# Second layer of a perceiver stack: first features through four banks, features made earlier, square root ahead of exponentials, two offsets moved

**Trace summary.** One profiled execution on the slowest core, in us unless ns is written; L12 is line 12 of the kernel. 1 busy time (PEld: TensorE's weight loads), 2 busy tenths in 40 slices (PEclk: granted clock), 3 DMA queues, 4 the chain that ended last, 5 costly groups with the idle time before them and its releaser, 6 DMA issues.

```text
span 3149.6 us, 70662 instructions
## 1 busy us (share of the span) xinstructions
PE 2851.0 (91%) x27313; PEld 1833.8 (58%) x27313; DVE 1733.2 (55%) x5660; ACT 1316.0 (42%) x3568; POOL 682.2 (22%) x1519
## 2 busy tenths in 40 slices
PE   8999987877889987998679997879999999999898
PEld 7888874555457765566456774534444444444465
DVE  5777766665246666757846665843333333333544
ACT  4655553432258862237538884411111121121221
POOL 2444440000047750004205662100000000000000
PEclk9999999998999997988769998989999999999999
DMA  5111110000011210031001113030000000000000
GB/s 130 48 48 45 47 36 2 2 2 2 4 47 46 48 41 3 5 108 57 6 22 52 40 33 139 2 132 1 1 1 1 1 1 1 1 1 1 1 1 14
DMA packets 125908, 92.25 MB, mean 29 GB/s; under 512 B 41027, under 2 KB 122566, under 8 KB 124230
## 3 DMA queue, kind: packets, MB, share of 16 engines
q1 hardware_dynamic: 125574, 87.74, 9.8%
HBM read 84.02 MB, written 3.67 MB: 28 GB/s over the span
## 4 chain that ended last, share of the span: by engine, by line
PE 53%; DVE 7%; issue 5%; POOL 4%; ACT 2%; DVEq 2%; POOLq 1%; ACTq 0%
PE banks L3306 24%; POOL probs L1208 3%; PE banks L918 2%; PE banks L3722 2%; PE banks L3713 2%; PE banks L3711 2%; PE banks L1650 2%; PE banks L899 1%; POOLq L1209 1%; PE banks L927 1%; PE banks L3367 1%; PE banks L886 1%; PE banks L1888 1%; PE banks L3361 1%; PE banks L1879 1%
## 5 line engine op out<-in xcount | busy, mean ns | idle before, releaser
L1008 ACT ACTIVATE probs<-probs,nbias 128x257 f32<-128x257 f32 x512 | 254.8, 507 | 0.1
L1208 POOL TENSOR_SCALAR probs<-probs,rinv 128x257 f32<-128x257 f32 x512 | 237.1, 483 | 28.5 <-DVE rinv L1102 25.1
L3306 PE MATMUL banks<-Wn,hT 128*64 128x512 f32 x1024 | 226.7, 595 | 0.0
L3306 PE MATMUL banks<-Wz,hT 128*64 128x256 f32 x2048 | 226.4, 379 | 0.0
L3306 PE MATMUL banks<-Wr,hT 128*64 128x512 f32 x1024 | 225.2, 592 | 0.0
L3572 POOL COPY rb<-hT 128x512 f32<-128x512 f32 x32 | 35.8, 1118 | 823.5 <-ACT hT L3379 798.4
L3306 PEld LDWEIGHTS banks<-Wz,hT 128*64 128x64 f32 x2048 | 147.1, 137 | 87.6 <-issue 18.3
L3546 DVE TENSOR_TENSOR pr<-hb,banks 128x512 f32<-128x512 f32 x32 | 22.0, 688 | 297.6 <-PE banks L3361 297.6
L712 POOL TENSOR_SCALAR probs<-probs,rinv 128x257 f32<-128x257 f32 x256 | 120.2, 483 | 207.6 <-DVE rinv L652 207.0
L3306 PEld LDWEIGHTS banks<-Wr,hT 128*64 128x64 f32 x1024 | 73.7, 137 | 132.4 <-issue 127.8
L3306 PEld LDWEIGHTS banks<-Wn,hT 128*64 128x64 f32 x1024 | 70.8, 137 | 132.8 <-issue 129.5
(11 more groups left out here) (630 smaller groups left out, 6463.8 us busy)
## 6 DMA issues: line engine op xcount, KB each, us to landing
kvT<-in_ctx_T SPq DMA_DIRECT2D x192, 128.5 KB
kv<-in_ctx SPq DMA_DIRECT2D x64, 128.0 KB
kv<-in_ctx SPq DMA_DIRECT2D x32, 256.0 KB
W<-in_L_ffn_W_T SPq DMA_DIRECT2D x2, 2048.0 KB
Wr<-in_L_ffn_w_hh_T SPq DMA_DIRECT2D x1, 4096.0 KB
Wn<-in_L_ffn_w_hh_T SPq DMA_DIRECT2D x1, 4096.0 KB
Wz<-in_L_ffn_w_hh_T SPq DMA_DIRECT2D x1, 4096.0 KB
v_last<-v_last SPq DMA_DIRECT2D x192, 8.0 KB, 1.6
```

Of the source, the lines that this page charges most:

```text
L1008: i = e.activation(s, s, ACT.Exp, bias=self.nbias[v][:, r:r + 1], scale=self.scale, accum_out=self.rows_sum[v][:, r:r + 1])
L1208: e.tensor_scalar(s, s, self.rinv[v][:, r:r + 1], 1.0, ALU.mult, ALU.mult)
L3306: mm = e.matmul(self.bank[b][hf * BATCH:(hf + 1) * BATCH, 0:n], lhs, rhs, start=start, stop=stop, tile_position=(0, hf * BATCH))
```

**Old kernel.**

| | before |
|---|---|
| median of three runs | 3151.24 us |
| profiled execution, its own time | 3151.34 us |
| span of the profiled execution | 3149.6 us |
| TensorE (PE) busy | 2851.0 us, 91% |
| VectorE (DVE) busy | 1733.2 us, 55% |
| ScalarE (ACT) busy | 1316.0 us, 42% |
| GpSimd (POOL) busy | 682.2 us, 22% |
| in 495 to 572 us (the first round): PE, DVE, ACT, POOL busy | 59.79, 41.93, 29.15, 1.26 us of 77 |
| in 572 to 650 us (the second round): PE, DVE, ACT, POOL busy | 62.63, 47.54, 30.02, 1.26 us of 78 |

**Task.**

```python
def _layer_norm(x, g, b):
    m = jnp.mean(x, axis=-1, keepdims=True)
    v = jnp.mean(jnp.square(x - m), axis=-1, keepdims=True)
    return (x - m) * jax.lax.rsqrt(v + 1e-05) * g + b
...
q = (src @ Wq + bq).reshape(b, s, H, DH)          # H = 16, DH = 64, s = 32
k = (src @ Wk + bk).reshape(b, s, H, DH)
v = (src @ Wv + bv).reshape(b, s, H, DH)
Q = jax.nn.elu(q) + 1.0                           # = min(exp(q), 1) + max(q, 0)
K = jax.nn.elu(k) + 1.0
KV = jnp.einsum('bshd,bshm->bhdm', K, v)
Z = 1.0 / (jnp.einsum('bshd,bhd->bsh', Q, K.sum(axis=1)) + EPS)
o = jnp.einsum('bshd,bhdm,bsh->bshm', Q, KV, Z).reshape(b, s, H * DH)
attn_out = o @ Wo + bo
x = _layer_norm(src + attn_out, g1, be1)
y = jax.nn.gelu(x @ W1 + b1, approximate=False) @ W2 + b2
return _layer_norm(x + y, g2, be2)
...
x = x + _L0_attn_ref(_layernorm(x, axis=-1), ...)
```

**Patch.** Six edits, all in `L0Attention`. In round 0 odd chunks go through banks 4 and 5, and there are four `ex` tiles in place of two. VectorE makes a chunk's features right behind the copy of the scores, ahead of the value and y additions of the step. The second half of the last `project` of a round goes to the bank of the values. At a round's end ScalarE loads the table of the square root, takes the root of the first norm, and only then the exponentials of chunk 6; the table for Gelu is loaded by a one-column activation before the hidden products are waited for. The relu of chunk 5 moves between the two copies of the turned tokens. The offset b2 is added once to be1 by GpSimd, and be2 is added to X by GpSimd.

```diff
@@ -1286,7 +1286,7 @@
         self.end_of_weights()
         C, DH, N = self.C, self.DH, self.ROUNDS
         self.feat = [[sb("qf", [P, C * R4]), sb("kf", [P, C * R4])] for _ in range(2)]
-        self.ex = [sb("ex", [P, R4]) for _ in range(2)]
+        self.ex = [sb("ex", [P, R4]) for _ in range(4)]
         self.vext, self.o_tok = ([sb(n, [P, wd]) for _ in range(2)] for n, wd in (("vext", H * (DH + 1)), ("o_tok", H * DH)))
         self.att = [sb("att", [P, 2 * P]) for _ in range(2)]
         self.rec = [sb("rec", [P, H]) for _ in range(2)]
@@ -1294,8 +1294,10 @@
         self.s1, self.x1T, self.s2 = (sb(n, [P, R4]) for n in ("s1", "x1T", "s2"))
         self.y_bo = [sb("y_bo", [P, R4]) for _ in range(2)]
         self.hT = sb("hT", [P, 4 * R4])
+        self.be1_b2, self.warm = sb("be1_b2", [P, P]), sb("warm", [P, 1])
         self.norm_signals()
         self.norm = Norm4(self, 2 * N)
+        self.be1_b2_ready, self.x_offset = sig("be1_b2_ready", 1), sig("x_offset", N)
         self.feature_mm, self.feature_exp, self.key_relu = sig("feature_mm", 16 * N), sig("feature_exp", 16 * N), sig("key_relu", 8 * N)
         self.feature_ready = sig("feature_ready", 16 * N)
         self.value_mm, self.values_ready = sig("value_mm", 8 * N), sig("values_ready", 8 * N)
@@ -1345,13 +1347,17 @@
                 self.features(e, r + 1, 7)
             self.outward(e, r)
 
+    def feature_bank(self, r, c, t):
+
+        return self.bank[t if r or c % 2 == 0 else 4 + t]
+
     def features(self, e, r, c):
         self.n_yT.wait_ge(e, r + 1)
         f = 16 * r + 2 * c
         for t, W in enumerate((self.Wq, self.Wk)):
             self.n_yT.wait_ge(e, 4)
-            self.feature_ready.wait_ge(e, f + t - 1)
-            e.matmul(self.bank[t][:, :], W[:, c * P:(c + 1) * P], self.prog.yT[:, r * R4:(r + 1) * R4],
+            self.feature_ready.wait_ge(e, f + t - (1 if r else 3))
+            e.matmul(self.feature_bank(r, c, t)[:, :], W[:, c * P:(c + 1) * P], self.prog.yT[:, r * R4:(r + 1) * R4],
                      start=True, stop=True).then_inc(self.feature_mm.up(), 1)
 
     def values(self, e, r, s, n):
@@ -1391,14 +1397,20 @@
                                  self.vext[z][own, h * 65:(h + 1) * 65], start=True, stop=True, tile_position=(b * SEQ, b * SEQ))
             i.then_inc(self.apply_mm.up(), 1)
 
+    def turns_bank(self, s, n):
+        return self.bank[self.VALUES if (s, n) == (3, 1) else self.TURNS]
+
     def project(self, e, r, s, n):
         self.o_ready.wait_ge(e, 16 * r + 4 * s + 4)
         self.bo_added.wait_ge(e, 4 * r + s)
         self.s2_ready.wait_ge(e, r)
         self.n_yT.wait_ge(e, 4)
-        self.oT_ready.wait_ge(e, 8 * r + 2 * s + n)
+        if (s, n) == (3, 1):
+            self.values_ready.wait_ge(e, 8 * r + 8)
+        else:
+            self.oT_ready.wait_ge(e, 8 * r + 2 * s + n)
         for q in range(4):
-            i = e.transpose(self.bank[self.TURNS][:, q * P:(q + 1) * P], self.o_tok[s % 2][:, (4 * n + q) * P:(4 * n + q + 1) * P], self.prog.ident[:, :])
+            i = e.transpose(self.turns_bank(s, n)[:, q * P:(q + 1) * P], self.o_tok[s % 2][:, (4 * n + q) * P:(4 * n + q + 1) * P], self.prog.ident[:, :])
         i.then_inc(self.o_turned.up(), 1)
 
     def onto_y(self, e, r, s):
@@ -1409,7 +1421,7 @@
 
     def turn_x1(self, e, r):
         self.s1_ready.wait_ge(e, r + 1)
-        self.values_ready.wait_ge(e, 8 * r + 8)
+        self.oT_ready.wait_ge(e, 8 * r + 8)
         for s in range(4):
             i = e.transpose(self.bank[self.VALUES][:, s * P:(s + 1) * P], self.s1[:, s * P:(s + 1) * P], self.prog.ident[:, :])
         i.then_inc(self.x1_turned.up(), 1)
@@ -1447,19 +1459,27 @@
                 if more and u in self.CHUNK_AT:
                     self.exp_features(e, r + 1, self.CHUNK_AT[u])
             if more:
-                self.exp_features(e, r + 1, 5)
+                self.exp_feature(e, r + 1, 5, 0)
+                self.exp_feature(e, r + 1, 5, 1)
             self.take_turned(e, r, 3, 0)
+            if more:
+                self.relu_key(e, r + 1, 5)
             self.take_turned(e, r, 3, 1)
+            self.load_table(e, ACT.Sqrt)
+            self.norm.act(e)
             if more:
-                self.exp_features(e, r + 1, 6)
-            self.norm.act(e)
-            if r == 3:
+                self.exp_feature(e, r + 1, 6, 0)
+            else:
                 for q in range(3):
                     self.next_root(e, q)
             self.x1_turned.wait_ge(e, r + 1)
             self.w1_mm.wait_ge(e, 4 * r)
             e.activation(self.x1T[:, :], self.bank[self.VALUES][:, :], ACT.Identity, bias=self.be1_col[:, 0:1],
                          scale=self.g1_col[:, 0:1]).then_inc(self.x1T_ready.up(), 1)
+            if more:
+                self.exp_feature(e, r + 1, 6, 1)
+                self.relu_key(e, r + 1, 6)
+            self.load_table(e, ACT.Gelu)
             self.w2_mm.wait_ge(e, r)
             for k in range(4):
                 self.w1_mm.wait_ge(e, 4 * r + k + 1)
@@ -1472,17 +1492,27 @@
     def take_turned(self, e, r, s, n):
         self.o_turned.wait_ge(e, 8 * r + 2 * s + n + 1)
         self.onto_mm.wait_ge(e, 4 * r + s - 1)
-        e.copy(self.oT[s % 2][:, n * 512:(n + 1) * 512], self.bank[self.TURNS][:, :]).then_inc(self.oT_ready.up(), 1)
+        e.copy(self.oT[s % 2][:, n * 512:(n + 1) * 512], self.turns_bank(s, n)[:, :]).then_inc(self.oT_ready.up(), 1)
+
+    def load_table(self, e, function):
+
+        e.activation(self.warm[:, :], self.prog.ones[:, 0:1], function)
 
     def exp_features(self, e, r, c):
-        for t, b in enumerate((self.bq, self.bk)):
-            f = 16 * r + 2 * c + t
-            self.feature_mm.wait_ge(e, f + 1)
-            self.feature_ready.wait_ge(e, f - 1)
-            e.activation(self.ex[t][:, :], self.bank[t][:, :], ACT.Exp, bias=b[:, c:c + 1]).then_inc(self.feature_exp.up(), 1)
-            if t:
-                self.feature_exp.wait_ge(e, f + 1)
-                e.activation(self.bank[t][:, :], self.bank[t][:, :], ACT.Relu, bias=b[:, c:c + 1]).then_inc(self.key_relu.up(), 1)
+        self.exp_feature(e, r, c, 0)
+        self.exp_feature(e, r, c, 1)
+        self.relu_key(e, r, c)
+
+    def exp_feature(self, e, r, c, t):
+        f, b = 16 * r + 2 * c + t, (self.bq, self.bk)[t]
+        self.feature_mm.wait_ge(e, f + 1)
+        self.feature_ready.wait_ge(e, f - 3)
+        e.activation(self.ex[2 * (c % 2) + t][:, :], self.feature_bank(r, c, t)[:, :], ACT.Exp, bias=b[:, c:c + 1]).then_inc(self.feature_exp.up(), 1)
+
+    def relu_key(self, e, r, c):
+        self.feature_exp.wait_ge(e, 16 * r + 2 * c + 2)
+        bank = self.feature_bank(r, c, 1)
+        e.activation(bank[:, :], bank[:, :], ACT.Relu, bias=self.bk[:, c:c + 1]).then_inc(self.key_relu.up(), 1)
 
     def dve(self, e):
         self.norm_dve(e)
@@ -1501,12 +1531,12 @@
                 s, j = u // 2, u % 2
                 if u < 7:
                     self.within_batch(e, r, u + 1)
+                if more and u - 1 in self.CHUNK_AT:
+                    self.make_features(e, r + 1, self.CHUNK_AT[u - 1])
                 if s < 3:
                     self.add_values(e, r, s + 1, j)
                 if j == 1 and s:
                     self.add_y(e, r, s - 1)
-                if more and u - 1 in self.CHUNK_AT:
-                    self.make_features(e, r + 1, self.CHUNK_AT[u - 1])
                 self.over_sums(e, r, u)
                 if r:
                     self.second_norm(e, r - 1, u)
@@ -1524,20 +1554,19 @@
             self.x1_turned.wait_ge(e, r + 1)
             e.tensor_tensor(four(self.s1), four(self.s1), row4(self.g1), ALU.mult)
             e.drain()
-            e.tensor_tensor(four(self.s1), four(self.s1), row4(self.be1), ALU.add)
+            self.be1_b2_ready.wait_ge(e, 1)
+            e.tensor_tensor(four(self.s1), four(self.s1), row4(self.be1_b2), ALU.add)
             e.drain()
             if more:
                 self.make_features(e, r + 1, 7)
             self.w2_mm.wait_ge(e, r + 1)
             e.tensor_tensor(self.s2[:, :], self.bank[self.TURNS][:, :], self.s1[:, :], ALU.add).then_inc(self.s2_ready.up(), 1)
             e.drain()
-        for part in range(7):
+        for part in range(6):
             self.second_norm(e, self.ROUNDS - 1, part)
 
     def second_norm(self, e, r, part):
         x = self.prog.X[:, r * R4:(r + 1) * R4]
-        if part == 0:
-            e.tensor_tensor(four(self.s2), four(self.s2), row4(self.b2), ALU.add)
         if part == 1:
             self.norm.start_dve(e, self.s2)
         if part == 2:
@@ -1545,16 +1574,15 @@
         if part == 3:
             e.tensor_tensor(four(self.s2), four(self.s2), row4(self.g2), ALU.mult)
         if part == 4:
-            e.tensor_tensor(four(self.s2), four(self.s2), row4(self.be2), ALU.add)
-        if part == 5:
+            self.x_offset.wait_ge(e, r + 1)
             e.tensor_tensor(x, x, self.s2[:, :], ALU.add)
```

(14 more changed lines are left out.)

**Predicted.** TensorE was taken to wait for VectorE and ScalarE at three kinds of places in this layer; 9 + 13 + 13 + 1.4 - 2, about 34 us less, gave 3117 us, range 3107 to 3129 us, faster at 0.95.

**After the run.** New time over old: 0.9852, so faster.

| | before | after |
|---|---|---|
| median | 3152.59 us (4 runs, 3150.47 to 3157.19) | 3104.86 us (4 runs, 3102.97 to 3113.14) |
| span of the profiled execution | 3149.6 us | 3101.2 us |
| second layer, from its first turning of rows to that of the third layer | 334.15 us | 278.62 us |

The ratio is 0.9852, with a 95% interval of 0.984 to 0.9865: 47.7 us faster, where 34 us was forecast.

A forecast was written before the change was run, and what follows sets the result against it.

The forecast's parts named there:

- Round 0 with a second pair of banks for the feature chunks: Round 0: a chunk limited by VectorE's some 2.2 us instead of a 3.46 us loop; seven chunks give about 9 us.
- The waits for the q features: Rounds 0 to 2: features made right behind the scores' copy are there in time; 13 of the remaining 16 us gained.
- The discount of 3 us: Rounds 0 to 2: only 13 of 16 us counted, since some turns into waits for the divided tokens.
- The round ends: Earlier root gives about 3.3 us in each of three rounds, free bank about half of 1.47 us in four: 13 us.
- The last norm without two additions: Last round's second norm loses two additions of 0.69 us: 1.4 us gained.
- GpSimd's added pass: Runs beside the variance and the rows of the norm after two rounds; 2 us taken off the gain.
- The prediction's way to a slower kernel: Freed waits reappear behind VectorE, GpSimd's passes hold up the norm's small operations: about 3160 us; slower at 0.02.
- the other layers unchanged: No other layer overlaps with the changed one, so the predicted gain carries to the whole kernel: 3117 us.

**Why the prediction was wrong in size and right in direction.**

The measured cause: with the change TensorE waited 36.9 us less in the second layer (76.8 to 39.9 us of idle time), its products there ran 18.6 us shorter (252.9 to 234.3 us busy) as the granted clock rose, from 0.85 to 0.95 of full speed in the layer's stretches to 0.93 to 1.00, and the layers around it gave back 7.1 us net in the profiled execution (9.1 us behind it, 7.8 of that in the eighth layer, against 2.0 us won in the first). 36.9 + 18.6 - 7.1 = 48.4 us of span.

- Round 0 with a second pair of banks for the feature chunks was put at 9 us, from a chunk's loop of 3.46 us against 2.2 us of VectorE's work. The stretch got 11.5 us shorter with that part alone and with the full change. The mechanism held: chunks came every 2.03 us. 7.9 us of it was idle time; the other 3.6 us was busy time, as the granted clock went from 0.95 to 1.00 in that stretch.
- The waits for the q features, 13 of 16 us, were sized well: with the features made earlier and nothing else TensorE was idle 15.6 us less. The discount of 3 us for waits that would turn into others was too large: the waits for q features fell by 16.8 us (25.5 to 8.7), of which some 1.2 us came back elsewhere. Again the products ran 4.9 us shorter on top.
- The round ends (the root of the norm taken ahead of the exponentials, and a free bank for the turned rows) were put at 13 us. With them alone TensorE was idle 12.5 us less and busy 11.0 us less, and the layer was 23.5 us shorter. The wait was sized well, though what stood before the root was two exponentials, a relu and a table load, not three exponentials.
- The last norm without two additions was put at 1.4 us: from the addition of the second product to the next layer it took 7.45 us before and 6.01 us after, 1.4 us (read from the two profiles; no run had this part alone).
- GpSimd's added pass was put at 2 us against. It cost about 0.4 us in each of two rounds, in the rows of the norm, 1.52 us for four operations beside the pass against 1.11 to 1.12 without. The prediction's way to a slower kernel, freed waits that only reappear behind VectorE, did not come about: 36.9 us of waits went for good.

The step that failed is the sum. Its waits came to 9 + 13 + 13 + 1.4 - 2 = 34 us against 36.9 us measured; the term for what shorter pauses do to TensorE's clock was missing altogether. It was in sight: before the change the granted clock was 0.91 to 0.95 in the first three rounds and 0.85 in the last, and the products with Wo took 1.95 us in the middle of the second round and 3.46 us at its end. The prediction spoke of these waits only as time that a pause itself takes. What shows that the clock is a cause, not a companion: with extra products in the pause at each round end, and the root as late as before, the products of the hidden layer behind it took 3.70 us at a granted clock of 1.00 at three of the four round ends, the full 2.4 GHz, where they took 5.23 to 6.49 us before (6.49 us at 0.56 in the second round), and 5.32 us in place of 6.76 at the other. The layer was 11.0 us shorter, and the kernel ran at 0.9968 of its time (0.9952 to 0.9983). Which pause slowed which products in the kernel before is not shown: the hidden products give 4.3 of the 18.6 us, the rest is spread over the layer.

The Trainium skill says under "TensorE: Matmul & The Clock Gate", in the section "HAM oscillation — how this bites in real kernels", that waits between bursts of products can put the array back to half rate, so that each burst begins slow. The trace agrees in part: at the end of the second round 4.8 us of idle time stood before hidden products that took 6.49 us in place of 3.70 us, but the products with Wo ahead of that pause had already run at a granted clock of 0.56.

The clock also explains why the gain is not 55 us, and here the prediction, which had the other layers unchanged, was lucky: in the profiled execution the miss would have been larger without it. The eighth layer was 7.8 us longer in the profile after, with the same work on all engines, at a granted clock of 0.75 against 0.84. Kernels with one part each fell on either side (136 or 143 us) without a pattern by part, so this is not shown to belong to the change; whether each timed run had it is not known.

**What to carry to other kernels.**

Where TensorE sets the time and the granted clock of a stretch is under 1.00, a removed pause can pay more than once: here 36.9 us less of pauses came with 18.6 us of faster products. Before summing waits, compare the duration of the products around each pause with that of the same products elsewhere; the difference is what a term of its own can reach, not what it will give. The hidden products took 24.6 us before and would take 14.8 us at 3.70 us for each round; the change won 4.3 of these 9.8 us. Where a pause cannot be removed, products that nobody reads can stand in it: 17 of them took 11.0 us off this layer.

**What the runs showed of the hardware.**

- The same layer can run at different granted clocks: the eighth, with the same instructions, ran at 0.83 or 0.84 in three of these kernels and at 0.75 or 0.76 in three others, 136 us against 143 to 144.
- The length of the last pause alone does not settle the clock: with the round ends alone, at the end of the second round TensorE had idled 2.06 us before the rows were turned, and the hidden products behind that took 6.09 us at a granted clock of 0.60; at the end of the first round of the full change they took 3.70 us at 1.00 behind 2.11 us.
- A small VectorE operation beside a GpSimd pass can be held up until the pass ends: the operation on the variance, 128 x 4, took 0.65 us beside it and 0.17 us without, and ended 0.02 to 0.03 us behind it (599.43 against 599.40 us in the second round after the change); the four row operations took 1.52 us against 1.11. Not all are: the reciprocal of 128 x 4 at 599.70 us took its 0.18 us in the middle of the second pass (599.36 to 600.62 us). The Trainium skill says under "GPSIMD Engine Reference", in the section "8. Key points", that GpSimd shares its SBUF interfaces with VectorE and that some VectorE instructions contend with it; the trace agrees on the contention.
